# Inverse square root of the layernorm in a graph-network kernel: the first step as six small links on VectorE, the last as four on GpSimd, begun two groups later

## The edit

`root_of` on GpSimd keeps its last four links (REFINE = 4). Its six links of the first step go to VectorE, as six links at the end of `moments_of` (MOMENT_LINKS = 11, seven links become thirteen), in another form: squares and products are made by a reduction (multiply) over two values, and the polynomial is completed to a square, so three of the six are reductions over broadcast or strided pairs, one a reduction over rows and two are additions and multiplications with constants. `root_of` begins at group after(k) + 4 instead of after(k) + 2, `mean_shift` at after(k) + 5 instead of + 4, and ScalarE's `ready` comes at after(k) + 6 instead of + 5. `root` gets two buffers. The root of the last batch but one is no longer begun in GpSimd's loop but behind it. The rings and the order of loads and stores on SyncE stay.

```diff
-    REFINE = 10
+    REFINE = 4
...
             def root_of(k):
...
-                pool.tensor_tensor(out=t, in0=w, in1=w, op=ALU.mult).then_inc(refined, 1)
+                pool.tensor_tensor(out=t, in0=y, in1=y, op=ALU.mult).then_inc(refined, 1)
                 yield
                 pool.wait_ge(refined, at + 1)
                 pool.tensor_tensor(out=t, in0=t, in1=v, op=ALU.mult).then_inc(refined, 1)
                 yield
                 pool.wait_ge(refined, at + 2)
-                pool.tensor_scalar(u, t, 0.375, -1.25, ALU.mult, ALU.add).then_inc(refined, 1)
+                pool.tensor_scalar(u, t, -0.5 * c, 1.5 * c, ALU.mult, ALU.add).then_inc(refined, 1)
                 yield
                 pool.wait_ge(refined, at + 3)
-                pool.tensor_tensor(out=t, in0=t, in1=u, op=ALU.mult).then_inc(refined, 1)
...
-                    if g == after(k) + 2:
+                    if g == after(k) + 4:
                         behind = root_of(k)
...
             for _ in behind:
                 pass
+            for _ in root_of(NK - 2):
+                pass
...
-                    if g == after(k) + 5:
+                    if g == after(k) + 6:
                         ready = after(k)
...
-            ANGLE_LINKS, MOMENT_LINKS = 4, 5
+            ANGLE_LINKS, MOMENT_LINKS = 4, 11
...
                 dve.wait_ge(moments, at + 5)
-                nc.vector.tensor_scalar(guess[:, k % 2, 0:n].bitcast(i32), var[:, k % 2, 0:n].bitcast(i32),
-                                        -0.5, 1597463007.0, ALU.mult, ALU.add).then_inc(guess_done, 1)
+                nc.vector.tensor_scalar(guess.bitcast(i32), by_group(newton[:, k % 2, 0, :], count).bitcast(i32),
+                                        -0.5, 1597463007.0, ALU.mult, ALU.add).then_inc(moments, 1)
+                yield
+                dve.wait_ge(moments, at + 6)
+                nc.vector.tensor_reduce(by_group(newton[:, k % 2, 1, :], count), twice(guess, count), X, ALU.mult).then_inc(moments, 1)
+                yield
+                dve.wait_ge(moments, at + 7)
+                nc.vector.tensor_reduce(h, newton[:, k % 2, 0:2, 0:n].rearrange("p r n -> p n r"), X, ALU.mult).then_inc(moments, 1)
+                yield
+                dve.wait_ge(moments, at + 8)
+                nc.vector.tensor_scalar(off, by_group(newton[:, k % 2, 2, :], count), s375, -5.0 / 3.0 * s375,
+                                        ALU.mult, ALU.add).then_inc(moments, 1)
+                yield
+                dve.wait_ge(moments, at + 9)
+                nc.vector.tensor_reduce(by_group(newton[:, k % 2, 3, :], count), twice(off, count), X, ALU.mult).then_inc(moments, 1)
+                yield
+                dve.wait_ge(moments, at + 10)
+                nc.vector.tensor_scalar(factor, by_group(newton[:, k % 2, 3, :], count), 1.0, 5.0 / 6.0,
+                                        ALU.mult, ALU.add).then_inc(moments, 1)
+                yield
+                dve.wait_ge(moments, at + 11)
+                nc.vector.tensor_reduce(by_group(root[:, k % 2, :], count), factors[:, k % 2, :, 0:count, 0:G].rearrange("p r i j -> p i j r"),
+                                        X, ALU.mult).then_inc(guess_done, 1)
                 yield
...
                 for k in range(NK - 2):
-                    if g == after(k) + 4:
+                    if g == after(k) + 5:
                         mean_shift(k)
```

More of the change, by code:

```diff
@@ L160, in gnn_program @@
         msum = sb("msum", [P, BATCH, G + 1])
-        var = sb("var", [P, 2, NJ])
-        guess = sb("guess", [P, 2, NJ])
+        newton = sb("newton", [P, 2, 4, NJ])
+        centred = sb("centred", [P, BATCH, G + 1])
+        factors = sb("factors", [P, 2, 2, BATCH, G + 1])
         fix = sb("fix", [P, NJ])
         fix2 = sb("fix2", [P, NJ])
-        root = sb("root", [P, NJ])
+        root = sb("root", [P, 2, NJ])
         rstd_mean = sb("rstd_mean", [P, STAGED, 2, NJ])
@@ L345, in root_of @@
                 n, at = STATS[k][1] * G, k * REFINE
-                v, w, t, u, y = var[:, k % 2, 0:n], guess[:, k % 2, 0:n], fix[:, 0:n], fix2[:, 0:n], root[:, 0:n]
+                v, t, u, y = newton[:, k % 2, 0, 0:n], fix[:, 0:n], fix2[:, 0:n], root[:, k % 2, 0:n]
                 c = math.sqrt(ROW)
@@ L779, in by_group, with twice @@
                 return t[:, 0:count * G].rearrange("p (i j) -> p i j", j=G)
+            def twice(t, count):
+                return t.rearrange("p i (j o) -> p i j o", o=1).to_broadcast([P, count, G, 2])
             def angle(b):
@@ L820, in moments_of @@
                 yield
+                v, h = newton[:, k % 2, 0, 0:n], newton[:, k % 2, 2, 0:n]
+                guess, factor = factors[:, k % 2, 0, 0:count, 0:G], factors[:, k % 2, 1, 0:count, 0:G]
+                off = centred[:, 0:count, 0:G]
+                s375 = math.sqrt(0.375)
                 dve.wait_ge(moments, at + 4)
@@ L823, in moments_of @@
                     dve.wait_ge(refined, (k - 1) * REFINE)
-                nc.vector.tensor_reduce(var[:, k % 2, 0:n], st[:, :, 2:9:3], X, ALU.add).then_inc(moments, 1)
+                nc.vector.tensor_reduce(v, st[:, :, 2:9:3], X, ALU.add).then_inc(moments, 1)
                 yield
                 dve.wait_ge(moments, at + 5)
-                nc.vector.tensor_scalar(guess[:, k % 2, 0:n].bitcast(i32), var[:, k % 2, 0:n].bitcast(i32),
-                                        -0.5, 1597463007.0, ALU.mult, ALU.add).then_inc(guess_done, 1)
+                nc.vector.tensor_scalar(guess.bitcast(i32), by_group(newton[:, k % 2, 0, :], count).bitcast(i32),
[21 more added lines that the diff above has]
+                                        X, ALU.mult).then_inc(guess_done, 1)
                 yield
```

## What the kernel has to compute

```
sc    = self connection of x (two small matmuls)          # per node, 160 values
conv  = lin2 of the summed messages                       # per node, 160 values
angle = 0.1 * (mid_s @ lin3_w) / sqrt(96) * node_attr
y     = x + cos(angle) * sc + sin(angle) * conv
out   = (y - mean(y)) / sqrt(var(y) + 1e-5)               # layernorm over the 160 values
```

## Baseline

| | before |
|---|---|
| median of three runs | 1676.55 us |
| the profiled execution | 1676.98 us |
| its span, first to last instruction | 1675.1 us |
| GpSimd busy | 1352.0 us (81%) |
| TensorE busy | 1307.0 us (78%) |
| VectorE busy | 1034.6 us (62%) |
| ScalarE busy | 815.2 us (49%) |
| mean granted TensorE clock | 0.903 |

### Profiler output for the unedited kernel

The page is one execution under the profiler, slowest core; times in us unless marked ns, Lnnn a source line. Parts: engine busy times, 40 slices in busy tenths (PEclk is TensorE's granted clock), DMA queues, the critical chain, the costliest instruction groups (busy, mean ns, idle before and its releaser), DMA issues. The chain is left out here.

```text
span 1675.1 us, 29301 instructions
## 1 busy us (share of the span) xinstructions
PE 1307.0 (78%) x8524; PEld 1149.1 (69%) x8524; DVE 1034.6 (62%) x4934; ACT 815.2 (49%) x1880; POOL 1352.0 (81%) x1189
## 2 busy tenths in 40 slices
PE   6999999999977768677777777677777187877773
PEld 5888888888866657666766666566666166666662
DVE  5888888888864554454455444554545067777776
ACT  3666666666643334333333333333333027777775
POOL 7777878787888888888888787888887488999985
PEclk9999999999997988888788887988888689999997
DMA  9993444445444444444444454444445668888854
GB/s 372 381 354 104 79 76 79 77 83 88 77 67 78 66 63 75 71 63 63 78 64 64 64 79 62 67 78 63 65 64 114 193 258 314 330 319 326 323 217 157
DMA packets 114764, 235.21 MB, mean 140 GB/s; under 512 B 17264, under 2 KB 77232, under 8 KB 111024
## 3 DMA queue, kind: packets, MB, share of 16 engines
q0 software_dynamic: 75264, 64.68, 28.8%
q1 hardware_dynamic: 28080, 137.15, 21.2%
q10 hardware_dynamic: 11264, 31.52, 5.8%
HBM read 135.88 MB, written 97.40 MB: 139 GB/s over the span
## 5 line engine op out<-in xcount | busy, mean ns | idle before, releaser
L304 POOL DMA_INDIRECT acc<-shared,row_sb x392 | 636.6, 1624 | 145.9 <-issue 98.4
L742 DVE TENSOR_TENSOR shared<-shared 128x192 f32<-128x192 f32 x196 | 70.4, 359 | 488.8 <-ACT shared L607 488.6
L506 PE MATMUL XTZ<-constants_sb,x_shared 128*128 128x128 f32 x588 | 120.1, 318 | 226.8 <-DMA x_shared<-x_odd,src_sb 226.6
L291 POOL DMA_INDIRECT x_shared<-xa,src_sb x196 | 214.5, 1094 | 60.2 <-issue 45.1
L291 POOL DMA_INDIRECT x_shared<-x_odd,src_sb x196 | 207.4, 1058 | 59.7 <-issue 45.4
L506 PEld LDWEIGHTS XTZ<-constants_sb,x_shared 128*128 128x128 f32 x588 | 67.3, 153 | 257.1 <-DMA x_shared<-x_odd,src_sb 244.6
L466 PE MATMUL OC<-constants_sb,shared 128*128 128x193 f32 x784 | 233.5, 385 | 0.0
L615 ACT COPY shared<-XTZ 128x384 f32<-128x384 f32 x196 | 93.7, 478 | 285.3 <-PE XTZ L506 285.1
L449 PE MATMUL OC<-shared 128*128 128x161 f32 x784 | 201.0, 342 | 2.5 <-ACT shared L579 2.1
L453 PE MATMUL OC<-shared 128*128 128x161 f32 x782 | 192.3, 331 | 0.0
L579 ACT ACTIVATE shared<-OC,is_last 128x161 f32<-128x161 f32 x392 | 155.0, 395 | 75.6 <-PE OC L453 41.4
(11 more groups left out here) (92 smaller groups left out, 2855.2 us busy)
## 6 DMA issues: line engine op xcount, KB each, us to landing
acc<-xnt_zeros SPq DMA_DIRECT2D x50, 644.0 KB
out<-shared SPq DMA_DIRECT2D x98, 320.0 KB, 9.0
x_shared<-xa SPq DMA_DIRECT2D x13, 2254.0 KB, 8.9
shared<-acc SPq DMA_DIRECT2D x13, 2254.0 KB, 15.4
dstrow_sb<-dst_rows ACTq DMA_DIRECT2D x49, 576.0 KB, 4.2
acc<-shared,row_sb POOLq DMA_INDIRECT x392
x_shared<-x_last SPq DMA_DIRECT2D x13, 448.0 KB, 9.4
x_shared<-xa,src_sb POOLq DMA_INDIRECT x196, 2.9
```

Of the source, the lines that this page charges most:

```text
L291: pool.indirect_dma_start(out=x_sb[:, slot, j * ROWA:(j + 1) * ROWA], out_offset=None, in_=(xa, x_odd)[j], in_offset=bass.IndirectOffsetOn ...
L304: pool.indirect_dma_start(out=acc, out_offset=bass.IndirectOffsetOnAxis(ap=row_sb[:, t:t + 1], axis=0), in_=comb_sb[:, k % RING, j, :], in ...
L506: last = nc.tensor.transpose(XT[:, b * P:(b + 1) * P], x_sb[:, a % X_RING, column:column + P], ident_sb[:, :])
```

## A guess before measuring

GpSimd was taken to set the 22.49 us frame; ten frames at 20.7 gain 18.0, others 5.3 and 3.2, the tail loses 0.3: 1676.5 - 26.2 = 1650.3 us (chance 0.52), range 1639 to 1662.

## On the chip

Change in run time: -1.3%.

The median of four runs is 1652.36 us (1650.89 to 1660.45), against 1676.89 before (four runs), with 1650.3 forecast: 24.5 us between the medians. The ratio of the runs is 0.9866, 95% interval 0.9833 to 0.9899, which is 22 us and well clear of none. That these two agree to 0.1 us is luck, for the runs of one kernel lie several us apart.

The account below looks back on a forecast made before the run.

Parts of the forecast that it names:

- GpSimd sets the pace; 19.35 alone: Node stage: GpSimd bounds the 22.49 us frame (one batch of seven groups); by itself it would need 19.35 after the change.
- The wait for the guess goes: GpSimd at the root's first link: its 1.44 us wait a frame for VectorE's guess disappears with the later start.
- Three pairs of links, 1.70: GpSimd's root: three of five pairs of links removed, 0.57 us each, save 1.70 us a frame.
- VectorE's three groups 3.14, 2.75, 2.80; loop 19.85: VectorE's groups 1 to 3 up to the angles' end, then ScalarE's sines and GpSimd from L341: a 19.85 us loop.
- y(6) waits for the third store: VectorE's L854 of a batch's group 6, y(6), waits 2.1 us for its ring slot's store; frames of 20.5.
- The queue's work, 20.2 a frame: SP's one DMA queue: 18.75 us from load issue to last store's landing, plus two stores at 0.74, gives 20.2.
- Rival (a): Ring and queue don't bind: frames of 19.35 to 19.85, gain 35 to 40 us, 1637 to 1642; chance 0.18.
- Rival (b): Ring binds harder, lag unrecovered or small links costlier: frames of 21.3 to 21.9, 1656 to 1662 us; chance 0.14.
- the port rule: VectorE's two-port tensor_scalar and a GpSimd instruction lock each other out; two waits of 1.3 us put the frame at 21.8.
- Rival (c): The wait of y(6) idles TensorE and its granted clock falls: frames of 24, slower at 1684 us; chance 0.06.
- The sum: Whole kernel: 18.0 from ten frames, 5.3 from two, 3.2 from the last, less 0.3 for the tail: 26.2 us.
- The tail, +0.3: After the last group's y(96): last chain starts 6.4 us behind it, six added links take 1.3; 0.3 us lost.

Follow-up runs that it names:

- ring20_nolinks: Changed kernel with 20 y ring slots and without the six links added on VectorE (less exact): 1640.31 us, one run; seven frames of 19.25.
- before_short: Kernel before with the root's first step (six GpSimd links) left out, nothing put on VectorE, less exact: 1666.37 us, one run; frames of 21.87.
- ring20: Changed kernel with 20 slots of the y ring instead of 18: 1643.39 us, ratio 0.9774 to the kernel before; frames of 19.68.
- mid: Changed kernel with the root begun half a group earlier and normalizing in its old place, 18 slots: 1638.70 us, ratio 0.9771 to the kernel before.
- mid_flat: Kernel mid without the spare fifth column in the small tiles centred and factors: 1656.92 us, one run; frames of 20.69.

## Review

### Why the prediction was right, point by point

- *GpSimd sets the pace; 19.35 alone.* Right: 19.25 in ring20_nolinks.
- *The wait for the guess goes.* Right: 21.2 us of waits before, 5.4 after, 3.5 of them the tail; alone it gives 22.48 - 21.11 = 1.37 against 1.44.
- *Three pairs of links, 1.70.* Right as the sum had it, together with the move. Named without its cover, though: the links also hid the sines. Alone they are worth 0.61 (before_short). My sum was safe only because its second loop (angles' end + 0.69 to L341) was in it for another reason, which is luck.
- *VectorE's three groups 3.14, 2.75, 2.80; loop 19.85.* Measured 3.08, 2.58 and 2.78 (1491.30, 1494.38, 1496.96, end of L790 at 1499.74), loop 19.67 (ring20). Against a plain group of 2.07 (1489.23 to 1491.30) a link costs 0.10 to 0.13.
- *y(6) waits for the third store.* Right, with its place. From y(5) to the load's issue 1510.27 - 1503.49 = 6.78, as read before, and the same in every frame. From the load's issue to the landing the prediction had 17.65; in this frame it is 1508.3 - 1489.57 = 18.7. Of the 1.1 us more, 0.7 are SyncE's issuing of the load's three transfers (the store is issued 2.57 behind the load, 1.88 before the change) and 0.4 the landing (16.2, 15.8 before); that stores still in the queue are the reason, as the prediction said without a price, is not shown. Over the ten frames it is 16.3 to 19.3 from the load to y(6), 18.2 in the mean of the first nine. The path from y(6) to the next y(5) is 16.35 (1487.14 to 1503.49) instead of 16.6; it is longer in two frames (17.42 and 16.76), and 16.5 in the mean. (6.78 + 18.2 + 16.5) / 2 = 20.7: the relation of the prediction gives the measured frame with the measured terms. With its own terms it gave 20.5; the 0.2 on top, for a landing that takes longer, was estimated without a sum, and that it fits so well is luck.
- *Long and short frames.* 19.66, 22.42, 19.69 begin in turn, as two relations that hold in turn would give, but then come 19.75, 20.54 and 20.70: each pair of frames follows the landing between them, and the landings scatter by 3 us. The forecast had only the mean.
- *The queue's work, 20.2 a frame.* Wrong. The step was to take 18.75 us of landings plus 0.74 for each of two more stores as work that can't overlap; ring20 does it in 19.68, ring20_nolinks in 19.25. The 20.7 that I took from "both together" is the ring relation alone. This error didn't show, because the ring's 20.5 was above it.
- *Rival (a)* is what the kernel does once the ring is out of the way (ring20: 1643, mid: 1639); the price, 35 to 40 us, measured 35.3 and 38.8 by the medians, each against the kernel before on its chip. *Rival (b)*'s two mechanisms can be switched on, though neither gives its 21.3 to 21.9: no lag recovered is 24.17 with a slot less, and the port rule is 20.69 with flat tiles in mid. *Rival (c)* costs time in one frame, the one of 22.42: TensorE in windows of 4 us and the matmuls of the first group behind the wait,

```profile
1405.00:1409.00 4.00, 2.20 (x8) 2.10 (x8) 3.61 (x14) 3.94 (x10) 4.00 (x5) 0.64 1.02 358
1409.00:1413.00 4.00, 4.00 (x19) 3.55 (x17) 3.58 (x18) 1.70 (x4) 4.00 (x5) 0.51 0.90 357
1413.00:1417.00 4.00, 4.00 (x33) 3.44 (x32) 3.52 (x18) 3.26 (x8) 2.69 (x4) 1.00 1.01 423
...
1553.00:1557.00 4.00, 4.00 (x20) 3.45 (x20) 4.00 (x18) 1.77 (x5) 4.00 (x5) 0.59 1.07 375
...
1406.80 2.47 PE L519 MATMUL W<-constants_sb,xnt_zeros 128*128 128x160 f32 x8 [2.56 <-DVE shared L868]
...
1414.18 1.25 PE L519 MATMUL W<-constants_sb,xnt_zeros 128*128 128x160 f32 x8
```

idle 2.56 us, then at a granted clock of 0.51 (the 1.2 GHz level) for some 5 us, eight matmuls in 2.47 instead of 1.25. GpSimd's first link waited 1.24 for the root there, and the path to the next y(5) was 17.4 (1405.39 to 1422.81) instead of 16.35: 1.1 us in one frame, far from the two groups in six at which the change would have lost. The clock falls once more, behind 2.91 us of idling (0.59 in 1553:1557), and there the path is 16.37, not longer; behind 2.57 us idle ahead of 1509.91 it stays at 1.00.
- *The sum.* It had 26.5 up to y(96) and -0.3 for the tail. Measured from the fourth load, y(96) comes 27.0 earlier and the node stage ends 26.7 earlier; the edge stage gives back 0.7 of it in these two profiles.
- *The tail, +0.3.* VectorE there, answering to the earlier trace rows:

```profile
1625.58 0.38 DVE L868 SCALAR_TENSOR_TENSOR shared<-W,trig_a,shared 128x160 f32<-128x160 f32 x1 [0.95 <-issue]
...
1632.10 0.19 DVE L798 TENSOR_REDUCE mdiff<-stats 128x12 f32<-128x24 f32 x1
...
1632.98 0.17 DVE L820 TENSOR_SCALAR factors<-newton 128x12 int32<-128x12 int32 x1
...
1634.22 0.18 DVE L841 TENSOR_REDUCE root<-factors 128x12 f32<-128x24 f32 x1
...
1634.48 2.06 DVE L888 TENSOR_SCALAR shared<-shared,rstd_mean,shift 128x160 f32<-128x160 f32 x7
```

The last chain starts 6.5 us after y(96) (6.4 forecast), its six added links take 1632.98 to 1634.22 (1.24; 1.3), the first L888 comes 8.9 after y(96) instead of 8.5, and the span ends 23.5 after it instead of 23.2.

What stays open: why the landings of the third store scatter by 3 us, and why one run of the change took 1660.45 and the other three 1650.89 to 1653.18. Runs of the kernel before on other chips scatter as widely (1669.43 to 1683.08), and only one run of each kernel is profiled.

### What to carry to other kernels

A step that is moved later moves everything behind it, and buffers that were sized for the old place pay: here one group later cost 1.06 us a frame until the ring had one or two slots more or the step stood half a group earlier. Write such a bound as a relation between two places in the loop and see whether lag is recovered in between: y(6) after y(5) let two frames share the loss, y(5) after y(5) with one slot less did not. And before links are taken off the engine that sets the pace, ask what waits they cover: three pairs worth 1.70 us brought 0.61 where they stood, while beginning the whole chain half a group later brought 1.37 for no added instruction.

### What the runs showed of the hardware that I had not expected

A TENSOR_SCALAR on VectorE of 28 values in a row can wait not for one GpSimd instruction but for a whole unbroken row of them: 4.06 us against 0.17, over L330, L374, L381 and L374 again (ring20_nolinks), and 2.85 over three (mid_flat). The first got in when GpSimd had a gap of some 0.1 us. Most other such links waited 0.1 to 0.5 us for the rest of one instruction, or not at all, and what decides between these is open. A fifth column beside each row of four in the destination kept all three links of mid at 0.15 to 0.18 us. And the one DMA queue moves a frame's loads and stores in 19.25 us, at a share near 1.0, though behind a load its landings had looked like 20.2 us of work.
